# Loading three weight matrices in eight chunks each, with a dependency per chunk

**Profile.** The page is one execution under the profiler, slowest core; times in us unless marked ns, Lnnn a source line. Parts: engine busy times, 40 slices in busy tenths (PEclk is TensorE's granted clock), DMA queues, the critical chain, the costliest instruction groups (busy, mean ns, idle before and its releaser), DMA issues.

```text
span 3284.7 us, 42151 instructions; the slowest of 8 cores (3275.1 to 3284.7 us)
## 1 busy us (share of the span) xinstructions
PE 2625.9 (80%) x14120; PEld 1166.7 (36%) x14120; DVE 991.9 (30%) x1704; ACT 1865.4 (57%) x2679; POOL 114.1 (3%) x189
## 2 busy tenths in 40 slices
PE   2457787787988778888988880069999999999997
PEld 0223232132222233322322220045556655565554
DVE  1665434233120354432221004822221222212221
ACT  2135665767789556777788993434344443444432
POOL 0010000000000000000000000000000000000000
PEclk9978898898989889988999995589999999999999
DMA  5332202112000011110000006711111111111100
GB/s 104 103 122 84 59 31 81 54 32 81 4 29 4 25 41 33 33 31 12 23 17 5 4 4 186 252 44 33 48 49 33 33 35 47 49 33 33 39 27 20
DMA packets 47490, 162.25 MB, mean 49 GB/s; under 512 B 6192, under 2 KB 6320, under 8 KB 45232
## 3 DMA queue, kind: packets, MB, share of 16 engines
q0 software_dynamic: 23520, 83.91, 9.1%
q1 hardware_dynamic: 23760, 75.63, 7.2%
HBM read 142.75 MB, written 25.17 MB: 51 GB/s over the span
## 4 chain that ended last, share of the span: by engine, by line
PE 58%; ACT 18%; issue 9%; DVE 7%; DMA 6%; ACTq 1%; DVEq 0%; POOL 0%; POOLq 0%; PEldq 0%; SPq 0%
ACT s_PT L514 10%; PE pSA L832 7%; PE pSB L832 7%; PE pSC L858 7%; PE pSD L858 7%; PE pSA L479 5%; PE pSB L479 3%; PE pBA L503 3%; PE pBB L503 3%; ACT s_PT L521 2%; DMA s_gbuf<-w2T 2%; PE pBA L783 2%; PE pSD L429 2%; PE pSD L447 2%; DMA s_gbuf<-w1Tp 2%
## 5 line engine op out<-in xcount | busy, mean ns | idle before, releaser
L514 ACT ACTIVATE s_PT<-pBA,s_cneg 128x1024 bf16<-128x1024 f32 x512 | 580.8, 1134 | 263.1 <-PE pBA L503 262.6
L514 ACT ACTIVATE s_PT<-pBB,s_cneg 128x1024 bf16<-128x1024 f32 x448 | 508.6, 1135 | 15.7 <-PE pBB L503 15.4
L503 PE MATMUL pBA<-s_QT,s_KT 64*128 64x512 bf16 x1152 | 243.5, 413 | 245.5 <-ACT s_PT L514 229.6
L479 PE MATMUL pSA<-s_PT,s_V 128*128 128x512 bf16 x960 | 405.6, 423 | 16.0 <-DVE s_PT L531 14.5
L479 PE MATMUL pSB<-s_PT,s_V 128*128 128x512 bf16 x960 | 400.5, 417 | 0.1
L531 DVE TENSOR_TENSOR s_PT<-s_PT,s_tri 128x256 bf16<-128x256 bf16 x256 | 74.0, 292 | 669.5 <-ACT s_PT L514 563.2
L832 PE MATMUL pSA<-s_ln3T,s_w1qT 128*128 128x256 bf16 x2048 | 265.5, 272 | 4.6 <-ACT s_ln3T L820 4.6
L832 PE MATMUL pSB<-s_ln3T,s_w1qT 128*128 128x256 bf16 x2048 | 265.6, 272 | 0.0
L503 PE MATMUL pBB<-s_QT,s_KT 64*128 64x512 bf16 x1152 | 244.0, 416 | 22.5 <-ACT s_PT L521 5.0
L503 PEld LDWEIGHTS pBA<-s_QT,s_KT 64*128 64x128 bf16 x1152 | 65.9, 94 | 493.6 <-issue 488.3
L735 ACT ACTIVATE s_rstdd<-s_st2d,s_eps 128x1 f32<-128x1 f32 x96 | 27.6, 288 | 370.7 <-DVE s_st2d L733 370.7
(11 more groups left out here) (145 smaller groups left out, 3044.1 us busy)
## 6 DMA issues: line engine op xcount, KB each, us to landing
s_xb<-x SPq DMA_DIRECT2D x64, 512.0 KB, 3.9
s_gbuf<-w1Tp POOLq DMA_DIRECT2D x32, 512.0 KB, 5.2
s_gbuf<-w2T POOLq DMA_DIRECT2D x32, 512.0 KB, 4.8
s_wst<-w2T SPq DMA_DIRECT2D x32, 512.0 KB, 5.6
s_wst<-w1Tp POOLq DMA_DIRECT2D x16, 1024.0 KB, 6.1
s_xb<-x POOLq DMA_DIRECT2D x32, 512.0 KB, 3.8
y<-s_outst SPq DMA_DIRECT2D x32, 512.0 KB, 3.0
OTS<-s_OTst POOLq DMA_DIRECT2D x64, 128.0 KB, 2.4
```

The lines of the kernel that those rows point to most:

```text
L479: par=par, c=c: e.matmul(pOT[:, 0:512], vsl, s_PT[bb][:, par * 512:(par + 1) * 512], start=(c == 0), stop=(c == nchunks - 1)),
L503: qb=qb: e.matmul(pST[:, par * 512:(par + 1) * 512], s_KT[par * 64: par * 64 + 64, pr * T + c * 128: pr * T + (c + 1) * 128], s_QT[qb][par ...
L514: S.add("ac", lambda e, pST=pST, bb=bb, pg=pg: e.activation(s_PT[bb][:], pST[:], AF.Exp, bias=s_cneg[:, 48 + pg:49 + pg], scale=0.125), re ...
```

**Timings so far.**

| what | value |
|---|---|
| time, median of 2 runs | 3288.43 us (3286.78 to 3290.08) |
| the profiled execution's own time | 3286.24 us |
| its span, slowest core | 3284.7 us (cores: 3275.1 to 3284.7) |
| granted TensorE clock of the cores | 0.902 to 0.911 |
| TensorE busy | 2625.9 us (80%) |
| ScalarE busy | 1865.4 us (57%) |
| VectorE busy | 991.9 us (30%) |
| longest first piece of the chain that ended last | DMA s_wqT<-wqT, 3.16 us to 24.38 us |
| VectorE's fill of s_V begins | 77.49 us |

**Computes.**

```python
def _quantize(W):
    gamma = jnp.mean(jnp.abs(W))
    return jnp.clip(jnp.round(W / (gamma + EPS)), -1.0, 1.0)

def attn(x, Wq, bq, Wk, bk, Wv, bv, Wo, bo):
    q = (x @ Wq.T + bq).reshape(B, T, H, D).transpose(0, 2, 1, 3)
    k = (x @ Wk.T + bk).reshape(B, T, H, D).transpose(0, 2, 1, 3)
    v = (x @ Wv.T + bv).reshape(B, T, H, D).transpose(0, 2, 1, 3)
    attn = jnp.einsum('bhqd,bhkd->bhqk', q, k) / scale
    attn = softmax(where(causal, attn, -inf))
    out = jnp.einsum('bhqk,bhkd->bhqd', attn, v)
    return out.transpose(0, 2, 1, 3).reshape(B, T, H * D) @ Wo.T + bo

def ffn(x, W1, b1, W2, b2):
    h = relu(x @ _quantize(W1).T + b1)
    return h @ _quantize(W2).T + b2

x = x + layernorm(attn(layernorm(x), ...))
x = x + layernorm(ffn(layernorm(x), ...))
```

**Change tried.** Each of the three weight loads becomes eight loads of 128 rows. Each chunk has a key of its own to be written and read; the semaphore key (the fourth argument of dma, nm) stays that of the matrix.

```diff
         for nm, sb, dr in (("wq", s_wqT, d_wqT), ("wk", s_wkT, d_wkT),
                            ("wv", s_wvT, d_wvT)):
-            dma("gp", sb[:].rearrange("p (c d) -> p c d", c=DC),
-                dr.rearrange("(c p) d -> p c d", p=128), nm, writes=[(nm,)])
+            for c in range(DC):
+                dma("gp", sb[:, c * D:(c + 1) * D],
+                    dr[c * 128:(c + 1) * 128, :], nm, writes=[(nm, c)])
 
...
             for c in range(DC):
                 S.add("ac", lambda e, c=c, sb=sb: e.activation(
                     s_sq[:], sb[:, c * D:(c + 1) * D], AF.Square),
-                    reads=[(nm,)], writes=[("sq",)])
+                    reads=[(nm, c)], writes=[("sq",)])
...
-                    reads=ln1T_keys + [("wq",)], writes=[(ppk,)])
+                    reads=ln1T_keys + [("wq", c)], writes=[(ppk,)])
...
-                    reads=ln1T_keys + [("wk",)], writes=[(ppk,)])
+                    reads=ln1T_keys + [("wk", c)], writes=[(ppk,)])
...
-                    reads=ln1T_keys + [("wv",)], writes=[(ppk,)])
+                    reads=ln1T_keys + [("wv", c)], writes=[(ppk,)])
```

**Outcome.** New time over old: 1.013, so slower.

The ratio of the changed kernel's time to the kernel before is 1.013, with a 95% interval of 1.0112 to 1.0148: slower by 1.3%, which on the 3290.8 us measured for the kernel before beside it is 43 us.

A forecast was written before the change was run, and what follows sets the result against it. The serial start, with every later stage behind it, was taken to be delayed by GpSimd's 21 waits before the first bias row: 3288.4 + 45 = 3333 us, 3318 to 3352 us in 8 cases of 10.

The forecast's parts named there:

- The squares begin sooner but don't set the start: First 77 us: ScalarE's squares begin some 15 us sooner, but the start is no longer set by them.
- GpSimd makes 21 round trips: GpSimd's queue before the first bias row: 21 full round trips, estimated at 4.0 + 0.6 = 4.6 us each.
- 4 us more for two changes of matrix: GpSimd's weight loads: two changes of matrix add 4 us, so the last chunk is issued near 104 us.
- The second bias row's load, and with it the end, 45 us later: Serial start: second bias row issued near 111.4 us, where it was 65.88, a delay of 45 us added to the time.
- Nothing gives the delay back: After the start: early x tiles wait in their buffers, gamma loads move with the chain, so the 45 us delay stays.
- Past 2% slower if a trip cost 5.8 us, as with paired loads: GpSimd's trips at 5.8 us: delay 70 us, time 3359 us; slower by over 2% given 10%.

**Why the prediction was right.**

The forecast was 3333 us, slower than before but within 2%; the measured ratio of 1.013 puts the time at 3290.8 x 1.013 = 3333.6 us. The mechanism was right; that the number fits to 1 us is luck, since errors of 2 to 4 us in its parts cancel, as told below. The main cause is GpSimd's waits between loads of one matrix, because the scheduler chains all loads that carry one semaphore key: 21 waits, 84.9 us of standing still, before it issues the bias row that the serial start needs. The row is then used at 104.28 us instead of 61.42 us, 42.9 us later; the rest of the waiting falls into time in which the kernel before didn't need the row either. This is shown by a run in which each chunk had its own semaphore key and nothing else differed: its ratio to the kernel before was 0.9989 against 1.013, and its fill of s_V began at 62.70 us instead of 117.97 us.

Step by step:

- *The squares begin sooner but don't set the start.* Right. The first chunk of Wq released ScalarE at 10.53 us instead of 24.45 us, 13.9 us sooner (I had said 15). The last square ended at 74.00 us, and ScalarE then waited 30.29 us for the bias row.
- *GpSimd makes 21 round trips (issue a chunk, wait until it has landed, take up the next), each 4.0 us to landing and 0.6 us to wake, 4.6 us in all.* Right in sum, partly by luck: a steady trip was shorter and the first longer. The 18 trips that aren't the first of a matrix average 4.35 us (six of them lie between 11.02 and 37.11 us), made of some 3.8 us from issue to landing and 0.49 us until the next issue. The first trip of the program took 7.9 us, beside the first loads of x, and the first of the two later matrices 4.95 us each. All 21 together take 96.1 us, 4.58 us each.
- *4 us more for two changes of matrix.* This term was too large, and it is the one mis-sized step. A change of matrix needs no wait, only an issue of 0.52 us; the longer trips that follow it are already in the 21. It should have been 1 us. So the last chunk went out at 100.28 us, not 104, and the load of the second bias row at 107.30 us, not 111.4.
- *The second bias row's load, and with it the end, 45 us later.* The load: 107.30 - 65.88 = 41.4 us in the slowest cores' traces; over all eight cores the serial start ends 42.7 us later on average. The cores of the kernel before were themselves spread from 72.8 to 76.2 us at that point, so a single core's trace is good to 2 or 3 us here. At the end it was 43 to 44 us. The forecast also started from 3288.4 us, where the kernel before measured 3290.8 us beside the change: a base 2.4 us too low and a delay about 2 us too large made 3333 us.
- *Nothing gives the delay back.* Right. The copy into s_cneg, the last step of the serial start, came 42.7 us later on average and the mean core ended 44.7 us later in the profiled executions. The x tiles were in their buffers, and the gamma loads moved with the chain: the first gamma sum started at 128.49 us instead of 88.00 us.
- *Past 2% slower if a trip cost 5.8 us, as with paired loads.* It did not: a steady trip, with one weight load in flight, took 4.35 us. The two trips that began with two weight loads in flight took 4.95 us, and the paired gamma loads still took 5.4 us to landing.

That the delay comes from what is queued behind the waits was shown by loading the two bias rows first and leaving the 21 waits in: the ratio fell to 1.0068. What remained was the next item in the queue, the gamma chunks, for which VectorE stood 12.21 us. The late weights themselves were hidden in the changed kernel, where the last square of Wk ended 30.29 us before the bias row came; with the rows first they set the end of the serial start, 10.2 us later than before on average. That the cost goes by waits and not by bytes was shown by loading two blocks at a time: with 9 waits and the same bytes the ratio was 1.003.

The Trainium skill, page "DMA: Bandwidth & Descriptors", section "Anatomy of one DMA — SWDGE (gpsimd) path", gives a fixed part of about 2.0 us per DMA, most of it the time until the write is known to have landed. That there is a fixed part agrees with these traces, which show more: 3.75 us from issue to landing for one chunk, of which about 2.6 us don't shrink with it, by an estimate from the two sizes tried (3.1 us of a trip, less 0.49 us until the next issue). Where it lies differs. For three chunks looked at closely (issued at 51.35, 82.90 and 95.78 us) the DMA engines were steadily busy from about 1.8 us after the issue until 3.3 to 3.5 us, and the load counted as landed 0.5 to 0.6 us later: here most of the fixed part stands ahead of the data.

**What to carry to other kernels.**

Cutting a load into pieces can pay only if the pieces are in flight together: one at a time they cost 1.3% here, and all in flight the serial start ended 13.2 us sooner, with no gain of the whole clear of noise. Look first at what the issuing engine waits for between them: a helper that chains loads by semaphore turns N pieces into N - 1 full round trips, here 4.35 us each, and everything behind them in that engine's program is late, whether or not it needs the pieces. Count the waits, read the length of one from a trace, and then ask what stands behind the last in the queue, who needs it and when: only the part that is later than that need costs time. The Trainium skill's section "Why a DMA increments its semaphore by 16 and not by 1", on the page "DMA: Bandwidth & Descriptors", asks for "One semaphore per in-flight slot, not one per stream", as a guard against reading data before it has landed; the run with a semaphore per chunk has that form and lost no time against the kernel before (a ratio of 0.9989).

**What the runs showed that I had not expected.**

- Doubling a chunk from 256 KB to 512 KB (as landed) made a lone trip only 1.3 us longer (4.35 to 5.6 us), less than the 45 / 24 = 1.9 us that a block takes when all the weights are in flight at once (the bias row behind them had landed some 45 us after the first issue; two x tiles were loaded beside them). Two loads in flight at a change of matrix made the trip 8.9 us.
- With no waits at all (a semaphore per chunk) the start ended 13.2 us sooner on average over the cores, yet the mean core ended only 8.0 us sooner and the slowest 4.8 us. In the profiled execution the cores' spans went from 3259.9 to 3279.5 us, wider than the kernel before (3275.1 to 3284.7), and the slowest of them, core 6, had been level with the others at the copy to s_cneg (60.8 us). From there to the copy into s_gs, half way through the attention, it took 1066.5 us, the other seven 1048.5 to 1057.6. So the loss arises later; why was not tried and stays open.
